# Values weighed and projected out for two pairs of heads at a time in one attention, and the maxima of another split on GpSimd

**Profiler page.** One profiled execution on the slowest core, in us unless ns is written; L12 is line 12 of the kernel. 1 busy time (PEld: TensorE's weight loads), 2 busy tenths in 40 slices (PEclk: granted clock), 3 DMA queues, 4 the chain that ended last, 5 costly groups with the idle time before them and its releaser, 6 DMA issues. The chain is left out here.

```text
span 2569.9 us, 57561 instructions
## 1 busy us (share of the span) xinstructions
PE 2249.2 (88%) x16717; PEld 1547.1 (60%) x16717; DVE 2012.2 (78%) x4930; ACT 1574.4 (61%) x4232; POOL 1109.8 (43%) x1827
## 2 busy tenths in 40 slices
PE   2999999999999999998989578898888889956665
PEld 1777777777777777776646345555555555534444
DVE  6788887788888878875545478888888888759997
ACT  2666666666666666664323258778878877734443
POOL 1444444444444444446611344444444444235665
PEclk9999999999999999999989779999999999988888
DMA  7200000000000000000122100000000000000000
GB/s 223 79 1 0 0 0 0 0 0 0 0 0 0 0 0 0 0 1 32 50 73 74 36 7 7 5 6 6 4 6 6 4 6 4 2 0 17 14 14 21
DMA packets 49546, 44.87 MB, mean 17 GB/s; under 512 B 6528, under 2 KB 40512, under 8 KB 49472
## 3 DMA queue, kind: packets, MB, share of 16 engines
q1 hardware_dynamic: 42256, 29.65, 3.9%
q0 software_dynamic: 6016, 13.64, 1.8%
q10 hardware_dynamic: 1200, 0.67, 0.1%
HBM read 24.02 MB, written 19.92 MB: 17 GB/s over the span
## 5 line engine op out<-in xcount | busy, mean ns | idle before, releaser
L484 POOL TENSOR_TENSOR a_probs<-a_probs,a_rden 128x256 f32<-128x256 f32 (+1 forms) x512 | 412.2, 826 | 643.7 <-DVE a_rden L524 643.7
L445 ACT ACTIVATE a_probs<-a_masked,a_nmax 128x128 f32<-128x128 f32 (+1 forms) x1024 | 450.5, 448 | 1.2 <-DVE a_nmax L518 1.2
L1613 DVE TENSOR_REDUCE q_nmax<-ps 128x2 f32<-128x512 f32 x512 | 346.0, 687 | 49.4 <-PE ps L1230 45.6
L513 DVE TENSOR_TENSOR a_masked<-ps,a_mask 128x768 f32<-128x768 f32 x256 | 244.9, 957 | 157.8 <-PE ps L363 148.2
L431 ACT ACTIVATE a_qkT<-ps 128x512 f32<-128x512 f32 x256 | 152.9, 597 | 324.9 <-PE ps L353 324.9
L1384 ACT ACTIVATE gate_up<-ps 128x512 f32<-128x512 f32 x512 | 294.2, 596 | 54.9 <-PE ps L1255 49.1
L518 DVE TENSOR_REDUCE a_nmax<-a_masked 128x2 f32<-128x256 f32 (+1 forms) x512 | 259.1, 548 | 8.9
L1230 PE MATMUL ps<-pool_a 128*128 128x256 bf16 x1024 | 199.6, 277 | 74.7 <-DVE q_nmax L1613 62.9
L363 PE MATMUL ps<-a_qkT 64*128 64x128 f32 (+1 forms) x2048 | 237.4, 350 | 1.4 <-ACT a_qkT L431 1.4
L387 PE MATMUL ps<-a_pT,pool_a 128*64 128x256 f32 (+1 forms) x2048 | 222.9, 338 | 1.7 <-DVE a_pT L530 1.2
L373 PE MATMUL ps<-ident,a_probs 128*128 128x128 f32 x1536 | 209.7, 273 | 0.1
(11 more groups left out here) (270 smaller groups left out, 4770.0 us busy)
## 6 DMA issues: line engine op xcount, KB each, us to landing
sorted_x<-pool_a SPq DMA_DIRECT2D x5, 1024.0 KB, 9.9
e_x<-sorted_x SPq DMA_DIRECT2D x80, 64.0 KB, 1.8
sorted_y<-e_y POOLq DMA_DIRECT2D x40, 128.0 KB, 2.2
gate_up<-in_gate_up SPq DMA_DIRECT2D x1, 4096.0 KB, 13.6
out<-f_o SPq DMA_DIRECT2D x32, 128.0 KB, 1.8
sorted_x<-b_rows,slot POOLq DMA_INDIRECT x64
sorted_x<-pool_a SPq DMA_DIRECT2D x16, 64.0 KB, 1.5
q_y_rows<-sorted_y,q_at POOLq DMA_INDIRECT x64, 2.6
```

Source lines behind the costliest of these rows:

```text
L445: e = act.activation(probs[:, c % 2, g, part], masked[:, c % 2, g, part], ACT.Exp, bias=nmax[:, c % 2, w, g:g + 1], accum_out=den[:, c % 2 ...
L484: g.tensor_tensor(part, part, spread(rden[:, c % 2, w, :], (w + 1) * P), ALU.mult).then_inc(p_ok, 1)
L513: v.tensor_tensor(masked[:, c % 2], b_s[:, :, 0:COLS], across(row, 2), ALU.add).then_inc(masked_ok, 1)
L1613: v.tensor_reduce(nmax[:, :, h], b_rows[h % 2].rearrange("p (w t) -> p w t", w=WIN), AX.X, ALU.max, negate=True).then_inc(max_ok, 1)
```

**Starting point.**

| what | us |
|---|---|
| time, median of 3 runs (2569.71 to 2572.29) | 2569.9 |
| time of the profiled execution | 2571.92 |
| its span | 2569.9 |
| first attention, 240 to 1140 us: PE, DVE, ACT, POOL busy | 900.0, 724.1, 602.1, 375.7 of 900 |
| second attention, 1900 to 2000 us: PE, DVE, ACT, POOL busy | 88.3, 88.5, 80.4, 47.0 of 100 |
| 1800 to 2100 us, DVE, L1563 and L1565 (the split) | 16.9 + 3.8 + 4.2 + 4.1 in x125 instructions |
| 1800 to 2100 us, POOL L1456 (the add ahead of the input statistics) | x12, 8.7 |

**Task.**

```python
# first attention: x is (32, 256, 128); 16 heads of 64, windows of 128, 32 gathered keys
h = x * rsqrt(mean(x * x) + EPS) * norm_w
q, k, v = proj(w_q), proj(w_k), proj(w_v)                  # (32, 16, 256, 64)
ll = einsum('bhnqd,bhnkd->bhnqk', qw, kw) * scale           # local, causal
lg = einsum('bhsd,bhgd->bhsg', q, kg) * scale               # the 32 keys with the highest score
attn = softmax(concatenate([ll, lg], axis=-1))
o = local part @ vw + global part @ vg
x = layernorm(x + x + o @ w_out)
...
# second attention: x is (32, 256, 128); 16 heads of 8 over all 256 rows
q, k, v = x @ qkv_w.T ; q = rmsnorm(q) ; k = rmsnorm(k)
attn = softmax(einsum('bnhd,bmhd->bhnm', q * scale, k))
x = layernorm(x + (attn @ v) @ proj_w.T + proj_b)
```

**Patch.** First attention: the values are weighed in even turns only, for two pairs one after the other (lag 4 in place of 3), into the two halves of one PSUM bank; one copy of 512 columns keeps both; and both pairs are projected out in odd turns (lag 5 in place of 4). The turned probabilities have four buffers in place of two. Second attention: the five instructions of each split go from VectorE to GpSimd, the second half's at the start of the next step, the first half's between `deviation_in` and `keep_x`.

```diff
-        TURN_LAG, WEIGH_LAG, OUT_LAG, H_AT = 2, 3, 4, 3
+        TURN_LAG, WEIGH_LAG, OUT_LAG, H_AT = 2, 4, 5, 3
+        TWOS = PAIRS // 2
...
-                    wait(pe, oT_ok, n + c)
-                    for w in range(WIN):
-                        for g in range(2):
-                            r = slice(g * HD, (g + 1) * HD)
-                            mm = pe.matmul(b_o[r, w * P:SEQ], vals[:, p, w, c * P + g * HD:c * P + (g + 1) * HD],
-                                           pT[:, c % 2, g, 2 * w * P:2 * w * P + (2 - w) * P], start=(w == 0), stop=(w == 1),
-                                           skip_group_check=True)
+                    wait(pe, oT_ok, n2 + c // 2)
+                    for k in (c, c + 1):
+                        for w in range(WIN):
+                            for g in range(2):
+                                r = slice(g * HD, (g + 1) * HD)
+                                mm = pe.matmul(b_o[r, (k % 2) * SEQ + w * P:(k % 2 + 1) * SEQ],
+                                               vals[:, p, w, k * P + g * HD:k * P + (g + 1) * HD],
+                                               pT[:, k % 4, g, 2 * w * P:2 * w * P + (2 - w) * P], start=(w == 0), stop=(w == 1),
+                                               skip_group_check=True)
                     mm.then_inc(o_ps, 1)
...
+                    for k in (c, c + 1):
+                        for w in range(WIN):
+                            mm = pe.matmul(b_attn[:, w * P:(w + 1) * P], oT[:, (c // 2) % 2, k % 2, w * P:(w + 1) * P], m.w_out[:, k, :],
+                                           start=(k == 0 and w == 0), stop=(k == PAIRS - 1), skip_group_check=True)
...
-                        if at:
+                        if at and j % 2 == 0:
                             weigh_values(at[0], p if j >= WEIGH_LAG else 1 - p, at[1])
...
-                        if at:
+                        if at and j % 2 == 1:
                             project_out(*at)
...
-                    v.tensor_copy(oT[:, c % 2, :], b_o[:, 0:SEQ]).then_inc(oT_ok, 1)
+                    v.tensor_copy(oT[:, (c // 2) % 2].rearrange("p k t -> p (k t)"), b_o[:]).then_inc(oT_ok, 1)
...
             def _(g):
+                def split_max(b, half):
+                    n = times(g, b, 2 * MAX_STEPS)
+                    heads, parts = nmax[:, :, half * HALF:(half + 1) * HALF], max_parts[:, half]
+                    g.wait_ge(max_ok, times(g, b, HEADS) + (half + 1) * HALF)
+                    wait(g, maxT_ps, times(g, b, 2) + (half - 1))
+                    g.sem_inc(gate_in, 1)
+                    for k in range(MAX_STEPS + 1):
+                        if k:
+                            g.wait_ge(chain_m, n + (half * MAX_STEPS + k))
+                        left = heads if k < 2 else rest[:]
+                        if k % 2 == 0:
+                            if k:
+                                g.sem_inc(gate_in, 1)
+                            g.tensor_copy(parts[:, :, k // 2, :], left).then_inc(parts_ok if k == MAX_STEPS else chain_m, 1)
+                        else:
+                            g.tensor_tensor(rest[:], left, parts[:, :, k // 2, :], ALU.subtract).then_inc(chain_m, 1)
...
                 def step(b, p, with_columns, with_rows, with_parts, with_x, with_out):
+                    if with_columns:
+                        split_max(b, 1)
                     if with_x:
                         add_rows(b + 3, 1 - p)
...
                         deviation_in(b + 3)
+                    if with_rows:
+                        split_max(b + 1, 0)
+                    if with_x:
                         keep_x(b + 3)
...
-                        if with_rows and h in (9, 10):
-                            split_max(b + 1, b16 + HEADS, 0, 2 * h - 17)
...
-                        if with_rows and h in (8, 9, 10):
-                            split_max(b + 1, b16 + HEADS, 0, 2 * h - 16)
...
                     if with_rows:
-                        split_max(b + 1, b16 + HEADS, 1, 0)
...
-                        split_max(b + 1, b16 + HEADS, 1, 3)
-                        split_max(b + 1, b16 + HEADS, 1, 4)
```

More of the change, by code:

```diff
@@ L268, in local_global_attention @@
         probs = sb("a_probs", [P, 2, 2, COLS])
-        pT = sb("a_pT", [P, 2, 2, COLS])
+        pT = sb("a_pT", [P, 4, 2, COLS])
         nmax, den, rden = sb("a_nmax", [P, 2, 2, 2]), sb("a_den", [P, 2, 2, 2]), sb("a_rden", [P, 2, 2, 2])
-        oT = sb("a_oT", [P, 2, SEQ])
+        oT = sb("a_oT", [P, 2, 2, SEQ])
         mask = sb("a_mask", [P, 2, 3, P])
@@ L376, in weigh_values @@
                 def weigh_values(b, p, c):
-                    n = times(pe, b, PAIRS)
-                    pe.wait_ge(pTa_ok, n + (c + 1))
-                    pe.wait_ge(pTv_ok, n + (c + 1))
+                    n, n2 = times(pe, b, PAIRS), times(pe, b, TWOS)
+                    pe.wait_ge(pTa_ok, n + (c + 2))
+                    pe.wait_ge(pTv_ok, n + (c + 2))
                     if c == 0:
@@ L382, in weigh_values @@
                         pe.wait_ge(vv_ok, times(pe, b, 2) + 2)
-                    wait(pe, oT_ok, n + c)
-                    for w in range(WIN):
-                        for g in range(2):
-                            r = slice(g * HD, (g + 1) * HD)
-                            mm = pe.matmul(b_o[r, w * P:SEQ], vals[:, p, w, c * P + g * HD:c * P + (g + 1) * HD],
-                                           pT[:, c % 2, g, 2 * w * P:2 * w * P + (2 - w) * P], start=(w == 0), stop=(w == 1),
-                                           skip_group_check=True)
+                    wait(pe, oT_ok, n2 + c // 2)
[7 more added lines that the diff above has]
+                                               skip_group_check=True)
                     mm.then_inc(o_ps, 1)
                 def project_out(b, c):
-                    pe.wait_ge(oT_ok, times(pe, b, PAIRS) + (c + 1))
+                    pe.wait_ge(oT_ok, times(pe, b, TWOS) + (c // 2 + 1))
                     if c == 0:
                         wait(pe, s_ok, b)
-                    for w in range(WIN):
-                        mm = pe.matmul(b_attn[:, w * P:(w + 1) * P], oT[:, c % 2, w * P:(w + 1) * P], m.w_out[:, c, :],
-                                       start=(c == 0 and w == 0), stop=(c == PAIRS - 1), skip_group_check=True)
+                    for k in (c, c + 1):
+                        for w in range(WIN):
+                            mm = pe.matmul(b_attn[:, w * P:(w + 1) * P], oT[:, (c // 2) % 2, k % 2, w * P:(w + 1) * P], m.w_out[:, k, :],
+                                           start=(k == 0 and w == 0), stop=(k == PAIRS - 1), skip_group_check=True)
                     mm.then_inc(attn_ps, 1)
@@ L434, in keep_v @@
                     act.wait_ge(v_ps, times(act, b, V_PARTS) + (k + 1))
-                    wait(act, o_ps, times(act, b, PAIRS) - PAIRS)
+                    wait(act, o_ps, times(act, b, TWOS) - TWOS)
                     act.activation(vals[:, p, k // 2, (k % 2) * 512:(k % 2 + 1) * 512], b_v[:], ACT.Copy).then_inc(va_ok, 1)
@@ L449, in keep_probs @@
                 def keep_probs(b, c):
-                    n = times(act, b, PAIRS)
                     act.wait_ge(t_ps, times(act, b, 2 * PAIRS) + (2 * c + 1))
-                    wait(act, o_ps, n + (c - 1))
-                    act.activation(pT[:, c % 2, 0, :], b_t[0][:, 0:COLS], ACT.Copy).then_inc(pTa_ok, 1)
+                    wait(act, o_ps, times(act, b, TWOS) + (c // 2 - 1))
+                    act.activation(pT[:, c % 4, 0, :], b_t[0][:, 0:COLS], ACT.Copy).then_inc(pTa_ok, 1)
                 def step(b, p, heads, before, front):
@@ L495, in step @@
                             norm(b + 1)
-                        if before and j == 5:
+                        if before and j == 6:
                             deviation(b - 1)
@@ L526, in keep_probs @@
                 def keep_probs(b, c):
-                    n = times(v, b, PAIRS)
                     v.wait_ge(t_ps, times(v, b, 2 * PAIRS) + (2 * c + 2))
-                    wait(v, o_ps, n + (c - 1))
-                    v.tensor_copy(pT[:, c % 2, 1, :], b_t[1][:, 0:COLS]).then_inc(pTv_ok, 1)
+                    wait(v, o_ps, times(v, b, TWOS) + (c // 2 - 1))
+                    v.tensor_copy(pT[:, c % 4, 1, :], b_t[1][:, 0:COLS]).then_inc(pTv_ok, 1)
                 def keep_outT(b, c):
-                    n = times(v, b, PAIRS)
-                    v.wait_ge(o_ps, n + (c + 1))
-                    wait(v, attn_ps, n + (c - 1))
-                    v.tensor_copy(oT[:, c % 2, :], b_o[:, 0:SEQ]).then_inc(oT_ok, 1)
+                    n = times(v, b, TWOS)
+                    v.wait_ge(o_ps, n + (c // 2 + 1))
+                    wait(v, attn_ps, n + (c // 2 - 1))
+                    v.tensor_copy(oT[:, (c // 2) % 2].rearrange("p k t -> p (k t)"), b_o[:]).then_inc(oT_ok, 1)
                 def keep_hT(b, p):
@@ L549, in keep_v @@
```

(22 more changed lines are left out.)

**Predicted.** TensorE was taken to bound the first attention, TensorE and VectorE, both 88% busy, the second. About 15 us net in the first (25 less 10) and 30 in the second made 45 us: 2525 us, range 2490 to 2556.

**Effect.** The kernel now needs 1.1% less time.

The changed kernel took 2542.3 us (2539.55 to 2543.04, 4 runs) against 2570.5 us (2569.71 to 2572.29, 4 runs) before: 28.2 us less, a ratio of 0.9886 with a 95% interval of 0.9873 to 0.9899. The profiled execution took 2542.81 us, its span 2540.8 us.

A forecast was written before the change was run, and what follows sets the result against it.

The forecast's parts named there:

- the forecast 15: First attention: net gain of about 15 us, from 25 us saved by pairing less 10 us lost in even turns.
- That TensorE sets the pace in the first attention: First attention: TensorE is busy 900 of 900 us while VectorE has 20% to spare.
- The saving of 0.2 us per two pairs, 25 us,: First attention, weighing and projecting out together: 0.2 us saved per two pairs, 128 times, 25 us.
- The loss of 10 us in turns 0 and 2, put down to the copy of q and k,: First attention: scores overtake the copy once projecting out is gone; 0.15 us twice a sequence, 32 times, 10 us lost.
- That an entry, once merged, is saved: First attention: weighing two pairs together halves the entries that leave TensorE's weight loader empty, 0.33 us before weighing, 0.17 before projection.
- That the split's first half is what costs, and the second half's is hidden,: Second attention: maxima waits fall mostly in turns 8 to 12, beside the first half's split; the second's lies in VectorE's waits.
- The 1.0 us per step for 30 us: Second attention: moving the splits off VectorE saves 1.0 us per step over about 30 steps, 30 us.
- That GpSimd's later start would do no harm: Second attention: GpSimd's split at step start delays the add for input statistics about 1.5 us, inside the slack until turn 1.
- The way to slower, stalls of 0.3 us in every pair on ScalarE and GpSimd,: Uneven turns stall scores and turning 0.3 us per pair of heads, 256 times, 77 us, giving 2600 us; slower 0.06.

**Why the prediction was right, and where its steps missed.**

The forecast was 2525 us, in a range of 2490 to 2556, with faster at 0.87; measured were 2542.3 us. Direction and range held, the gain came out at 28 us in place of 45. The first attention's net of 12 us is close to the forecast 15 in part by luck: the saving and the loss were both larger than forecast, and the errors offset each other.

**Main cause of the outcome.** Two things made the kernel faster. In the second attention GpSimd's addition to x held a small cast of VectorE's split in 28 of 30 steps, for 0.716 us where such a cast takes 0.15, and the next scores waited for VectorE. Moving only that addition one place later, with all splits left on VectorE, shortened the cast to 0.311 us and gave 11.4 us; moving the split to GpSimd, with the first attention as before, gave 21.9 (2550.1 us against 2572.0). An estimate from these durations puts 0.56 of the 0.72 us won there in each step on the holding, and the rest on the instructions that left VectorE. In the first attention, weighing two pairs of heads together takes TensorE 1.45 us in place of 2 x 0.80, which is 19 us in 128 such joint weighings; with that alone the kernel took 2554.0 us against 2572.0. Projecting two pairs out together then took 7 us back.

**That TensorE sets the pace in the first attention** was right. The time followed its groups: per sequence, weighing fell from 8 x 0.801 to 4 x 1.451 us and projecting out from 8 x 0.539 to 4 x 0.986, together 0.97 us less; the ways into the scores in even turns, which have no projection out, rose by 2 x 0.195 (from turning) and 2 x 0.093 (from the value projection), together 0.58 more. The difference, 0.40 us, times 32 is 12.7; the stretch fell by 12.1.

**The saving of 0.2 us per two pairs, 25 us,** was too small: it was 0.15 by weighing and 0.09 by projecting out, 31 us in all.

**The loss of 10 us in turns 0 and 2, put down to the copy of q and k,** was right in kind and too large in size, and it was not the whole loss. The copy was to cost 0.15 us in each of two turns a sequence. With q and k projected earlier, so that the copy was done 1.55 us ahead of the scores, turning took 0.804 us ahead of the scores and 0.711 ahead of the value projection, 0.093 us apart; of the 0.195 us that the change had added between turning and scores, 0.102 were therefore the wait for the copy. That is 6.5 us in 64 turns.

**That an entry, once merged, is saved** is the step that failed. The price of going on to the scores was counted nowhere in the even turns, and it is 0.093 us in all four of them. Before, it stood behind the projection out, in every turn: one pair took 0.54 us and two take 0.99, so a pair costs 0.45 and the entry into the scores 0.09. In even turns it now stands behind the turning or behind the value projection (0.954 us against 0.861), so it was moved and not saved: 4 x 0.093 x 32 = 12 us. Both losses together are 0.58 x 32 = 18 us, where 10 were forecast. Net, pairing the projection lost 0.58 - 0.37 = 0.21 us a sequence, 7 us: with two pairs weighed together and one projected out in every turn the first attention took 1079.1 us, against 1085.9 in the changed kernel. That the price hangs on the scores' products of 64 rows fits all of these pairs of groups, but no run changed the number of rows.

**That the split's first half is what costs, and the second half's is hidden,** was right. The first half alone on GpSimd gave 19.4 us of the 21.9. The second half's move shortened the interval at the step's end by 0.14 us, and the next gave 0.13 back.

**The 1.0 us per step for 30 us** in the second attention was mis-sized: the step fell by 0.70 us. TensorE's wait for the maxima went from 24.9 to 12.6 us in 300, about 1.0 us a step, just as counted; but not every wait taken away shortens the step: VectorE's own wait for TensorE grew from 16.8 to 24.6 us in the same 300. I also read the cast of 0.71 us as a heavy instruction, without asking why the same cast takes 0.15 us one turn later. That question names the cause: it ended 0.03 us after GpSimd's addition in 28 of 30 steps, and 0.03 us after a subtraction of GpSimd in the other two.

**That GpSimd's later start would do no harm** was right. From 1800 to 2100 us of the changed kernel VectorE never waits for the add that feeds the input statistics, and its wait for GpSimd's scale factors of q and k is what it was, 7.2 us in 300 against 7.0.

**The way to slower, stalls of 0.3 us in every pair on ScalarE and GpSimd,** did not come: in 900 us of the changed first attention TensorE waited for GpSimd's probabilities once, 0.9 us, and for ScalarE's copy 0.10 us in two turns of eight.

The median moved by 28.2 us and the two stretches by 31.8; the rest is mostly the untouched stretch between them, which differs by up to 5 us from one profiled kernel to another.

**What to carry to other kernels.**

When one instance of a small instruction takes four times as long as its twins, look at what the neighbouring engine does in that moment: here VectorE's cast ended with GpSimd's addition in nearly every step, and a change of order on GpSimd gave half of what moving the work gave. Merging groups of matmuls saves the entry only if the group behind them doesn't charge it somewhere else: list each ordered pair of groups with its start-to-start time before and after, and count all of them. And when a wait is taken away, look whether its idle time is gone or only has another name. The Trainium skill, Perfetto Trace Analysis, "Optimizing Scalar/DVE Operations", warns that moving work from VectorE to GpSimd might not help because they share a port; here it helped, by 21.9 us, and reordering GpSimd's work alone, which moves nothing, helped by 11.4: the meeting of the two engines was itself a large part of what the split cost.

**What the runs showed of the hardware.**

- VectorE's cast of 128x16 took 0.716 us while GpSimd added 128x256 elements, 0.311 us when it met only the last part of another GpSimd instruction, and 0.15 us alone. Written as an addition of two tiles in SBUF it was held as long (0.723 us). Each held one ended some 0.03 us after GpSimd's. In the same turns VectorE's reductions from PSUM, which ran beside GpSimd's work, kept their 0.68 us.
- The same group of fp32 matmuls on TensorE has a price that depends on what follows: q and k took 0.968 us ahead of turning and 1.061 ahead of the weighing; the value projection 0.861 ahead of projecting out and 0.954 ahead of the scores; turning, behind the weighing, 0.711 ahead of the value projection and 0.804 ahead of the scores, whose input was long there. That is 0.093 us each time. Turning also took 0.056 us more behind the weighing than behind q and k (0.711 against 0.655). The scores take 0.86 whether weighing or a projection follows.
- TensorE's granted clock was 1.00 (2.4 GHz) from 240 to 1140 us and from 1600 to 2100 us, before, after and in the experiments whose intervals are given here, so these differences are not the clock.
